# GpSimd's, SyncE's and side work of a fused attention and feed-forward kernel put in the order in which its inputs arrive, with the row maxima 28 tiles ahead

**Trace summary.** The page is one execution under the profiler, slowest core; times in us unless marked ns, Lnnn a source line. Parts: engine busy times, 40 slices in busy tenths (PEclk is TensorE's granted clock), DMA queues, the critical chain, the costliest instruction groups (busy, mean ns, idle before and its releaser), DMA issues.

```text
span 424.9 us, 7280 instructions
## 1 busy us (share of the span) xinstructions
PE 399.9 (94%) x2534; PEld 185.9 (44%) x2534; DVE 343.9 (81%) x623; ACT 318.9 (75%) x627; POOL 124.3 (29%) x189
## 2 busy tenths in 40 slices
PE   8889989999999899999999999998899989999996
PEld 5454435434453344434443355333454434443433
DVE  2998986979898877999788998898579978899612
ACT  7307876888788766988777887887579877788883
POOL 5172325043411425025420435025140351000100
PEclk9999998999999989999999999999899999999999
DMA  6563551237223461346323461334413451221000
GB/s 167 176 203 117 190 157 53 64 100 254 70 83 109 154 208 25 96 142 216 96 81 109 154 216 51 102 112 172 129 51 109 162 184 58 84 56 59 3 27 25
DMA packets 40712, 49.13 MB, mean 116 GB/s; under 512 B 6650, under 2 KB 23323, under 8 KB 40672
## 3 DMA queue, kind: packets, MB, share of 16 engines
q1 hardware_dynamic: 40676, 48.67, 37.2%
HBM read 27.48 MB, written 20.68 MB: 113 GB/s over the span
## 4 chain that ended last, share of the span: by engine, by line
PE 76%; DMA 9%; ACT 6%; SPq 3%; POOL 2%; DVE 2%; issue 1%; DVEq 0%; POOLq 0%
PE ps_u L310 27%; PE ps_e L286 23%; PE ps_m L275 11%; DMA q_stack<-max_rows 5%; ACT probs L486 4%; PE ps_side L238 3%; PE ps_side L245 2%; PE ps_side L252 2%; PE ps_e L294 2%; PE ps_side L256 1%; SPq L819 1%; DMA k_scratch<-parts 1%; PE ps_side L241 1%; DMA w2T<-in_w2t 1%; DMA k_stack<-k_scratch 1%
## 5 line engine op out<-in xcount | busy, mean ns | idle before, releaser
L560 DVE TENSOR_REDUCE negmax<-ps_m 128x1 f32<-128x512 f32 x512 | 320.1, 683 | 52.2 <-PE ps_m L275 49.4
L486 ACT ACTIVATE probs<-ps_e 128x512 f32<-128x512 f32 x512 | 268.9, 602 | 56.3 <-PE ps_e L286 56.0
L275 PE MATMUL ps_m<-k_stack,q_stack 62*128 62x512 f32 x512 | 184.8, 454 | 2.6 <-DVE k_stack L567 1.3
L286 PE MATMUL ps_e<-q_stack,k_stack 64*128 64x512 f32 x512 | 171.9, 437 | 8.9 <-DMA q_stack<-max_rows 7.9
L310 PE MATMUL ps_u<-probs,v_ones 128*32 128x512 f32 x1024 | 137.2, 608 | 0.2 <-ACT u_sb L449 0.2
L286 PEld LDWEIGHTS ps_e<-q_stack,k_stack 64*128 64x128 f32 x512 | 83.5, 187 | 120.6 <-ACT probs L486 84.3
L275 PEld LDWEIGHTS ps_m<-k_stack,q_stack 62*128 62x128 f32 x512 | 83.1, 186 | 18.1 <-DVE negmax L560 9.1
L688 POOL TENSOR_TENSOR max_parts<-negmax,ones 128x16 fp32r<-128x16 f32 x32 | 7.1, 221 | 165.5 <-DVE negmax L560 165.3
L310 PEld LDWEIGHTS ps_u<-probs,v_ones 128*32 128x32 f32 x1024 | 20.2, 108 | 38.5 <-issue 35.0
L678 POOL TENSOR_TENSOR parts<-qk_f,ones 128x512 fp32r<-128x512 f32 x14 | 14.6, 1040 | 37.6 <-ACT qk_f L449 37.6
L724 POOL TENSOR_SCALAR xn<-x_all,mv,rstd 128x128 f32<-128x128 f32 x28 | 21.9, 794 | 0.7
(11 more groups left out here) (79 smaller groups left out, 218.5 us busy)
## 6 DMA issues: line engine op xcount, KB each, us to landing
q_stack<-q_scratch SPq DMA_DIRECT2D x62, 128.0 KB, 2.5
k_stack<-k_scratch SPq DMA_DIRECT2D x62, 128.0 KB, 2.7
q_scratch<-parts SPq DMA_DIRECT2D x14, 512.0 KB, 3.8
k_scratch<-parts SPq DMA_DIRECT2D x14, 512.0 KB, 3.5
w_sb<-in_w SPq DMA_DIRECT2D x8, 256.0 KB, 3.3
w2T<-in_w2t SPq DMA_DIRECT2D x8, 256.0 KB, 3.6
u_scratch<-u_sb SPq DMA_DIRECT2D x112, 18.0 KB
heads<-u_scratch SPq DMA_DIRECT2D x7, 256.0 KB, 3.4
```

The source lines that it names most:

```text
L275: nc.tensor.matmul(ps_m[:, m % ROUND, :], rows(q_stack, group, i, M_ROWS)[:, c * P:(c + 1) * P], rows(k_stack, group, i, M_ROWS), start=Tr ...
L286: nc.tensor.matmul(ps_e[:, slot % ROUND, :], rows(k_stack, group, i, E_ROWS)[:, c * P:(c + 1) * P], rows(q_stack, group, i, E_ROWS), start ...
L486: nc.scalar.activation(probs[:, n // GH % 3, n % GH, :], ps_e[:, E_SLOTS[n] % ROUND, :], ACT.Exp, scale=float(HD) ** -0.5).then_inc(e_done, 1)
L560: nc.vector.tensor_reduce(negmax[:, group % 2, column:column + 1], ps_m[:, m % ROUND, :], AX_X, ALU.max, negate=True).then_inc(m_done, 1)
```

**Starting point.**

| | before |
|---|---|
| measured time, median of 3 (lowest to highest) | 426.35 us (425.75 to 429.41) |
| profiled execution's own time | 426.76 us |
| span of the profile | 424.9 us |
| TensorE busy | 399.9 us (94%) |
| VectorE busy | 343.9 us (81%) |
| ScalarE busy | 318.9 us (75%) |
| GpSimd busy | 124.3 us (29%) |
| DMA, share of 16 engines (queue 1) | 37.2%, 48.67 MB |
| mean granted TensorE clock | 0.988 |

**Task.**

```python
# x: (8, 512, 128) f32; 16 heads of 8; 8 sets of feed-forward weights, inner width 512
xn = layernorm(x)
q, k, v = (split_heads(xn @ W) for W in (Wq, Wk, Wv))          # (8, 16, 512, 8)
v_r = einsum('bhnd,sd->bhns', v, rope)                          # rope: (512, 8)
p = softmax(einsum('bhnd,bhmd->bhnm', q, k) / sqrt(8))          # (8, 16, 512, 512)
o = einsum('bhnm,bhms->bhns', p, v_r)
o = einsum('bhnt,ts->bhns', o, rope)
attn = merge_heads(o) @ Wo + bo
h1 = einsum('gmh,goh->gmo', xg, W1) + b1[:, None, :]            # xg: xn as (8, 512, 128)
h2 = einsum('gmo,gho->gmh', h1, W2) + b2[:, None, :]
out = x + attn + h2
```

**Patch.**

- `LAG` goes from 26 to 28, and one more visit of m tiles stands in the startup. `max_visit` follows: it is computed from `LAG`.
- The side jobs of a batch take other visits: q, k, v and the weights' product come earlier, the outputs of the batch before come behind them, and the last batch has a table of its own.
- VectorE's reciprocals, statistics and aggregates come one or two visits earlier.
- GpSimd multiplies the biases before the second split of maxima of a batch instead of behind it (in the first batch the bias product stays behind it and only the addition of the first bias comes ahead of it), and normalises before the third split instead of behind it.
- SyncE loads the next weights behind the store of the last sums, loads heads before it stores maxima, and loads the reciprocals right behind their store; in the first batch it loads the second weights before it stores the first sums.
- The sums of a group are stored by one DMA of all 128 rows of u_sb (256 KB) instead of four of 9 rows each; `u_scratch` grows from 9 to 32 rows a head.

```diff
-LAG = 26
+LAG = 28
...
 SIDE_OF = [
-    {1: ("q", 1), 5: ("k", 1), 9: ("v", 1), 13: ("w12", 1), 17: ("xnT", 2), 11: ("out0", -1), 15: ("out1", -1)},
-    {1: ("q", 1), 3: ("k", 1), 7: ("v", 1), 15: ("w12", 1), 19: ("xnT", 2), 11: ("out0", -1), 13: ("out1", -1)},
-    {2: ("q", 1), 6: ("k", 1), 10: ("v", 1), 14: ("w12", 1), 18: ("xnT", 2), 11: ("out0", -1), 13: ("out1", -1)},
+    {1: ("q", 1), 3: ("k", 1), 5: ("v", 1), 9: ("w12", 1), 13: ("out0", -1), 15: ("out1", -1), 17: ("xnT", 2)},
+    {1: ("q", 1), 3: ("k", 1), 7: ("v", 1), 11: ("w12", 1), 13: ("out0", -1), 15: ("out1", -1), 19: ("xnT", 2)},
+    {0: ("q", 1), 2: ("k", 1), 6: ("v", 1), 10: ("w12", 1), 14: ("out0", -1), 16: ("out1", -1), 18: ("xnT", 2)},
 ]
-SIDE_AT = {first_visit(b) + v: (name, b + of) for b in range(B) for v, (name, of) in SIDE_OF[b % 3].items()
+LAST_OF = {9: ("out0", -1), 11: ("out1", -1)}
+SIDE_AT = {first_visit(b) + v: (name, b + of) for b in range(B)
+           for v, (name, of) in (SIDE_OF[b % 3] if b < B - 1 else LAST_OF).items()
            if 0 <= b + of < B}
-SIDE_AT |= {0: ("xnT", 1), 3: ("k", 1), 5: ("w12", 0)}
+SIDE_AT |= {0: ("xnT", 1), 5: ("w12", 0), 9: ("v", 1), 13: ("w12", 1)}
...
-        u_dram = nc.dram_tensor("u_scratch", [H, HD + 1, T], F32).ap()
+        u_dram = nc.dram_tensor("u_scratch", [H, 32, T], F32).ap()
...
             keep_warm(ps_u, 9)
             m_visit(8)
             keep_warm(ps_u, 9)
+            m_visit(9)
...
-                    act.wait_ge(u_out[group % NG], 64 * (group // NG))
+                    act.wait_ge(u_out[group % NG], 16 * (group // NG))
...
-                    if b > 0 and place == 5:
+                    if b > 0 and place == 4:
                         reciprocals(b - 1)
-                    if b + 2 < B and place == 7:
+                    if b + 2 < B and place == 6:
...
-                    if b + 2 < B and place == 9:
+                    if b + 2 < B and place == 7:
                         aggregate(b + 2)
...
                     split_qk(b + 1, 1)
-                split_max(4 * b + 2)
                 if b == 0:
                     pool.wait_ge(side_evac, job("w12", 0) + 1)
                     add_bias(0)
-                if b < B - 1:
-                    pool.wait_ge(side_mm, job("w12", b) + 1)
+                if 0 < b < B - 1:
                     multiply_b1(b + 1)
+                split_max(4 * b + 2)
                 if b > 0:
                     norm(b - 1)
-                split_max(4 * b + 3)
+                if b == 0:
+                    pool.wait_ge(side_mm, job("w12", 0) + 1)
+                    multiply_b1(1)
                 if b + 2 < B:
                     inverse_std(b + 2)
                     normalise(b + 2)
+                split_max(4 * b + 3)
                 if b < B - 1:
                     pool.wait_ge(side_evac, job("w12", b + 1) + 1)
                     add_bias(b + 1)
-                if b < B - 1:
                     split_max(4 * b + 4)
...
-                for j in range(GH):
-                    sp.dma_start(u_dram[GH * g + j, :, :], u_sb[32 * j:32 * j + HD + 1, g, :]).then_inc(u_out[g], 16)
+                sp.dma_start(u_dram[GH * g:GH * g + GH, :, :].rearrange("j r t -> (j r) t"), u_sb[:, g, :]
+                             ).then_inc(u_out[g], 16)
...
                 if b > 0:
                     tiles_done(4 * b - 1)
                     load_stack(3)
-                    if not last:
-                        sp.wait_ge(side_mm, job("w12", b) + 1)
-                        load_ffn(b + 1)
                     store_u(b - 1, 3)
-                store_max(4 * b + 1)
+                if 0 < b < B - 1:
+                    sp.wait_ge(side_mm, job("w12", b) + 1)
+                    load_ffn(b + 1)
                 if b > 0:
                     load_heads(b - 1)
+                store_max(4 * b + 1)
...
                 if b > 0:
                     store_rden(b - 1)
+                    load_rden(b - 1)
                 if not last:
                     sp.wait_ge(qk_split, 4 * b + 4)
                     store_k(0)
+                    if b == 0:
+                        sp.wait_ge(side_mm, job("w12", 0) + 1)
+                        load_ffn(1)
                     store_u(b, 0)
-                if b > 0:
-                    load_rden(b - 1)
                 store_max(4 * b + 2)
                 if not last:
                     tiles_done(4 * b)
                     stored(b + 1)
                     load_stack(0)
-                    if b == 0:
-                        sp.wait_ge(side_mm, job("w12", 0) + 1)
-                        load_ffn(1)
```

More of the change, by code:

```diff
@@ L535, in _ @@
             act.wait_ge(pv_done, TILES // GH)
-            act.wait_ge(u_out[NG - 1], 64 * (B - 1))
+            act.wait_ge(u_out[NG - 1], 16 * (B - 1))
             for n in range(2):
@@ L827, in store_u @@
                     sp.wait_ge(den_in, 16 * b)
-                for j in range(GH):
-                    sp.dma_start(u_dram[GH * g + j, :, :], u_sb[32 * j:32 * j + HD + 1, g, :]).then_inc(u_out[g], 16)
+                sp.dma_start(u_dram[GH * g:GH * g + GH, :, :].rearrange("j r t -> (j r) t"), u_sb[:, g, :]
+                             ).then_inc(u_out[g], 16)
             def load_heads(b):
                 for g in range(NG):
-                    sp.wait_ge(u_out[g], 64 * b + 64)
+                    sp.wait_ge(u_out[g], 16 * b + 16)
                 if b > 0:
```

**After the run.** Run time went down by 3.2%.

The changed kernel takes 413.25 us (median; 411.67 to 415.12) against 426.83 us for the kernel before in the same comparison: a ratio of 0.9675, with a 95% interval of 0.9615 to 0.9735. The prediction was 414 us.

The account below looks back on a forecast made before the run. The prediction took TensorE to bound the kernel, with its idle time to be given back: 426.35 - 12 (waits) - 2 (clock) + 1.4 (startup) + 0.5 (store) = 414.2 us. It predicted 414 us, range 408.5 to 420.5.

Parts of the forecast that it names:

- TensorE's idle time is what can be given back: Whole kernel: TensorE, busy 399.9 of 424.9 us, bounds it, VectorE and ScalarE keep up, so only its idle time can go.
- 12 of the 13.8 us of waits go: TensorE's waits for the DMA of maxima (7.9 us) and GpSimd's splits (5.9 us): 12 of 13.8 us were expected to go.
- The lead cures the DMA waits: Scoring tiles: 28 tiles ahead, two groups of three are transposed about 2 us earlier, against a longest DMA wait of 2.0 us.
- The clock gives back 2 us: Slices after the stalls, at granted clock 0.66, 0.67 and 0.75: they lose 1.7, 1.3 and 1.0 us, of which 2 us counted.
- The lead costs 1.4 us: Startup: two more tiles before the first scoring tile, at VectorE's pace of 683 ns each, cost 1.4 us.
- The bigger store costs 0.5 us: Store of sums: 256 instead of 72 KB a group, 5.9 MB over 32 groups with DMA 37% busy, costs 0.5 us.
- The feared way out: SyncE's wait for sums and GpSimd's earlier bias product: maxima delayed 2 us beyond the lead in 7 batches gives about 428 us.

**Why the prediction was right, and which of its steps was not.**

**The main cause.** The kernel is faster because three events in which GpSimd split a group's maxima late no longer hold TensorE up. With only these three mended, by moving the projection of k two visits forward in every third batch and one bias product behind a split in the first, the kernel took 419.03 instead of 427.06 us (a ratio of 0.9805, 0.9749 to 0.9861): 8.0 of the whole change's 13.6 us. In the traces of the two the batches that held an event are 2.7, 2.5 and 4.2 us shorter, and the other four changed by less than 0.5 us. Part of the 8.0 us came through the clock: time multiplied by mean granted clock is 414.9 to 416.4 us against 418.7 to 421.3 us, some 4.6 us apart in the mean, which leaves some 3.4 us for a higher granted clock. This fits the slow slices of the kernel before, one behind each event, but no run set the clock by itself, and with one store of sums instead of four, and nothing else changed, the second and third late split were still there (1.64 and 1.65 us of wait) while the granted clock behind them stayed at 1.00. The rest of the gain, some 5.6 us, came with what is left of the new order (GpSimd's in the later batches, SyncE's, VectorE's and the side jobs') together with the lead; in the traces it is 0.8 to 1.2 us in each of the first seven batches. All of the change without the lead took 416.13 against 427.56 us. The parts of the order were not run one by one, so which of them brought these 0.8 to 1.2 us a batch is open.

**TensorE's idle time is what can be given back: right.** TensorE was busy 399.9 of 424.9 us before and 401.0 of 411.4 us after. VectorE's reduction took 683 ns a tile in both and still did not set the pace.

**12 of the 13.8 us of waits go: right in sum.** The waits of scoring tiles for the DMA of the maxima and of transposes for GpSimd's split fell from 13.8 to 1.8 us, by 12.0 us. That each microsecond of wait is one of time was taken for granted, and it doesn't hold in general: the lead alone took 4.5 us of these waits away and left the time as it was.

**The lead cures the DMA waits: the step that failed.** The forecast gave the 7.9 us of DMA waits to the lead of 28 tiles and the 5.9 us to GpSimd's order. With the lead alone the kernel took 426.83 against 427.56 us, a ratio of 0.9986 (0.9949 to 1.0022), and 4.2 us of DMA waits stayed. Put on top of the three mended splits the lead gave nothing either: 420.09 against 419.03 us. The DMA waits had two sources. Up to 3.2 us were the tail of late splits, since they went from 7.9 to 4.7 us with nothing but those mended. Others were SyncE's queue: the rows of maxima lay ready behind stores of sums and a load of reciprocals. The lead alone makes this wait longer instead of covering it, since the rows are ready earlier and the queue is not: at one place they were ready at 196.51 instead of 198.02 us, and their store was issued at 199.50 instead of 198.76 us. In the changed kernel, at the same place, they wait 0.02 us. What the lead earned shows where the new order itself is late: loading the heads before the maxima are stored made a wait of 0.31 us one of 1.82 us at 26 tiles ahead, and at 28 it is gone. Worth of the lead on top of the order: 416.13 to 413.25 us, with overlapping intervals of the ratios, but executions that don't overlap once time is multiplied by granted clock (410.8 to 412.2 against 409.6 to 410.1 us). Some 1.5 to 3 us are likely, and not shown beyond noise.

**The clock gives back 2 us: the right place, sized too small, as far as the runs tell.** Behind the stalls the granted clock of slices of 4 to 5 us was 0.66, 0.67 and 0.75, and these slices alone lost 4.0 us against full clock. All of them are gone: the changed kernel shows 1.00 from 46 us on. The mean granted clock of an execution went from 0.983 (median of 13 of the kernel before) to 0.992 (of 4 of the changed one); by an estimate, 0.9% of 427 us, that is 3.8 us. What the forecast didn't see is the startup: there the profiled execution of the changed kernel had 0.57 from 20 to 28 us, where that of the kernel before had 1.00. Two kernels with the startup unchanged tell the price: with that slow slice the first scoring tile started at 34.9 us, without it at 32.7 us, 2.2 us apart. The slow slice in the startup is not made by the change, since the kernel with only the three splits mended has it too.

**The lead costs 1.4 us: right in size, by half for another reason.** The forecast reckoned two more reductions of 683 ns in the startup. The startup grew by 0.9 us (35.9 us to the first scoring tile, against 35.0 us with all of the change but the lead, both at a granted clock of 0.57 from 20 to 28 us), and the end by 0.5 us: from the last m tile to the last e tile it is 16.9 instead of 16.4 us, since two more scoring tiles are left without a maxima tile beside them.

**The bigger store costs 0.5 us: too much.** 256 KB a group instead of 72 KB made no difference in the changed kernel (414.82 us with four small stores, 413.25 us with one, at ratios of 0.9679 and 0.9675 to the kernel before), and alone on the old kernel it took 424.21 against 427.56 us; by time multiplied by granted clock about 1 us of that gain is the store's. The forecast also counted 5.9 MB over 32 groups, where the profiles show 28 stores and 5.3 MB more.

**The feared way out was real but small.** The forecast feared that SyncE, which now waits for the sums to land before it stores the maxima of a batch's second group, would delay them by 2 us more than the lead covers in each of 7 batches. With all of the change but the lead SyncE waited 2.9 us for the landing in the second batch, and the ready rows 1.0 us for their store; TensorE's wait grew from 0.31 to 1.82 us there, and at 28 tiles ahead it is gone.

That the sum came out within 1 us is in part luck: in the two profiled executions the steady part gained 16.7 us and not 14, and the startup gave back 3.2 us and not 1.4, of which 2.2 us are the slow slice that the change doesn't make.

**What to carry to other kernels.**

Read a wait backwards past the name it is booked on. A wait for a DMA may be that of an engine that was late two steps earlier, or of an issuing queue with other work in front; compare the time at which the data was ready with the time of the issue before buying lead. More lead is paid for at both ends of the kernel, here with about 1.4 us, and here it shows a gain only on top of the new order: while the issuing queue has other work in front, data that are ready earlier only wait longer.

Don't take a booked wait for its worth in time. Three late splits booked with 5.9 us were worth 8.0 us, through the transfers that were late behind them and, it seems, the slow clock that followed; 4.5 us of waits that the lead alone took away were worth nothing. Compare the two traces batch by batch: that shows whether the time went where the stall was.

**What the runs showed of the hardware.**

For some of the kernels the granted clock explains most of the spread between executions. In 13 executions of the kernel before the times went from 423.24 us at a mean granted clock of 0.992 to 430.17 us at 0.976, and their product stayed within 419.8 to 421.0 us. For this reason the gain of 3.4 us that was measured for the single store alone is put at about 1 us above. With the lead alone it explains less: 424.49 us at 0.996 and 425.85 us at 0.984 have products of 422.8 and 419.0 us.

A slow slice often follows a stall of TensorE, but not every stall. In the kernel before the granted clock fell to 0.50 with the end of waits at 64.30 us (2.65 us long) and 299.42 us (1.98 us), and some 1.5 us behind one that ended at 147.87 us (1.64 us), and it stayed at 1.00 behind those that ended at 292.79 (1.64 us) and 348.54 us (1.62 us). With the single store alone it stayed at 1.00 behind late splits of 1.64 and 1.65 us at 148.88 and 292.39 us.

The slow slice of the startup came in six of the eight profiled executions at 0.57 to 0.59 from 20 to 28 us, in that of the single store alone at 0.65 and 0.93, and not in that of the kernel before. TensorE was about equally busy ahead of it in the changed kernel and in the one before (17.3 and 17.2 us of the first 20 us). TensorE in the kernel with only the three splits mended, in the slow slice:

```profile
24.14 2.10 PE L262 MATMUL ps_u<-ones 128*128 128x256 bf16 x9
```

The same nine matmuls take 1.16 us in the kernel before, at granted clock 1.00 (2.4 GHz), a factor of 1.8, so most of the group ran at the lower level (1.2 GHz). What sets the slice off isn't seen. The Trainium skill, "TensorE: Matmul & The Clock Gate", section "Part 1: The HAM clock gate", says that the clock has these two levels only, and that the number of matmuls which run at the lower one at a kernel's start differs from run to run. The slice here comes later, behind some 20 us at full clock, and the rows show only that it too differs between executions.
